# Softmax attention: row maxima of two heads at once in two row tiles, and one shared bank for all small work

### Which function is being tuned?

```python
# B = 8, S = 512, D = 256
def _L0_xattn_ref(q, k, v, kv_mask, Wq, bq, Wk, bk, Wv, bv, Wo, bo):
    qh = (q @ Wq.T + bq).reshape(B, Qlen, N_HEADS, HEAD_DIM).transpose(0, 2, 1, 3)
    kh = (k @ Wk.T + bk).reshape(B, Klen, N_HEADS, HEAD_DIM).transpose(0, 2, 1, 3)
    vh = (v @ Wv.T + bv).reshape(B, Klen, N_HEADS, HEAD_DIM).transpose(0, 2, 1, 3)
    score = jnp.einsum('bhqd,bhkd->bhqk', qh, kh) / np.sqrt(HEAD_DIM).astype(np.float32)
    score = jnp.where(kv_mask[:, None, None, :], score, jnp.float32(-10000.0))
    attn = jax.nn.softmax(score, axis=-1)
    out = jnp.einsum('bhqk,bhkd->bhqd', attn, vh)
    out = out.transpose(0, 2, 1, 3).reshape(B, Qlen, D_MODEL)
    return out @ Wo.T + bo

x = x + _L0_xattn_ref(_layernorm(x), ctx_1024, ctx_1024, mask, ...)
x = x + _L0_ffn_ref(_layernorm(x), ...)      # experts chosen by a policy on the last row of each batch
x = x + _L1_xattn_ref(_layernorm(x), ctx_1024, ctx_1024, ...)
x = x + _L1_ffn_ref(_layernorm(x), ...)
```

### Which lines change?

The heads h and h + 8 form a pair. Their maxima matmuls no longer read 97 rows each: three of the products of parts are the leading ones, and with the mask row they fill 49 rows, on partitions 0 to 48 for the first head and 64 to 112 for the second. The two matmuls go to two row tiles of TensorE and to two neighbouring PSUM banks, and one VectorE reduction over 128 x 2 x 512 gives both maxima. So the maxima leave out the three smallest products; the scores themselves keep all six (100 rows, 113 for the second half of the heads, whose gap is filled with zeros). There are two such pairs of banks where three single banks stood. The banks of ScalarE's and of VectorE's small work become one, with waits on both engines' readers. In a quad the order becomes score, pair, score, weighted values, score, pair, score; the rows of maxima move to the middle of their quad, and the second output, the second half of the value projection and the policy work of the last batch move to later quads.

```diff
-K_MAX = K_MASK + 1
-K_ALL = K_MASK + 4
-Q_PARTS = (0, 0, 0, 1, 1, 2)
-K_PARTS = (0, 1, 2, 0, 1, 0)
+Q_PARTS = (0, 0, 1, 0, 1, 2)
+K_PARTS = (0, 1, 0, 2, 1, 0)
+
+
+LEADING = 3
+PAIR_ROWS = (tuple(HD * j + (j >= LEADING) for j in range(PAIRS)),
+             tuple(HD * (j + 4) if j < LEADING else HD * (j - LEADING) for j in range(PAIRS)))
+MASK_ROW = (48, 112)
+MAX_ROWS = (slice(0, 49), slice(64, 113))
+NEG_ROW = (97, 48)
+GAP = (51, 64)
+SCORE_ROWS = (100, 113)
...
-    MX_RING = 3
+    OUT_AT = (10, 12)
+    V_AT = (11, 14)
...
-        ps_max = [ps(f"max{i}", [P, S]) for i in range(MX_RING)]
+        ps_max = [ps(f"max{i}", [P, KC, S]) for i in range(2)]
         ps_pv = ps("pv", [P, S])
-        ps_a = ps("act", [P, S])
-        ps_d = ps("dve", [P, S])
+        ps_m = ps("misc", [P, S])
...
-        POLICY_AT = (1, 2, 3, 7, 9, 10)
-
-        first_banks = (ps_a, *ps_score)
+        POLICY_AT = (1, 2, 10, 12, 13, 14)
...
+        def head_of(g, hh):
+
+            return HC * (hh % KC) + HG // KC * g + hh // KC
...
-            def maxima(b, v):
-
-                for s in range(NT):
-                    n = b * 64 + (4 * v + s)
-                    dve.wait_ge(max_ready, n + 1)
-                    nc.vector.tensor_reduce(neg_max[:, (v // HG) % 2, s, v % HG:v % HG + 1], ps_max[(4 * v + s) % MX_RING][:], AX.X,
-                                            ALU.max, negate=True).then_inc(max_read, 1)
+            def maxima(b, k):
+
+                i, t = divmod(k, NT)
+                dve.wait_ge(max_ready, b * N_PAIRS + (k + 1))
+                half = HG // KC
+                nc.vector.tensor_reduce(neg_max[:, (i // half) % 2, t, i % half:HG:half], ps_max[k % 2][:], AX.X,
+                                        ALU.max, negate=True).then_inc(max_read, 1)
...
+                    items = D_FIRST if isinstance(bb, int) and bb == 1 else D_LATER
+                    last_read = {KEYS1: "neg1", V0: "neg3" if items is D_FIRST else "out0", V1: "neg4"}.get(item)
+                    if last_read:
+                        pe.wait_ge(d_empty, d_before(bb - 1) + (items.index(last_read) + 1))
...
-            def head_scores_max(b, par, v, s):
-                n = b * 64 + (4 * v + s)
-                if v % HC == 0 and s == 0:
-                    pe.wait_ge(stacked[v // HC], b * 192 + 192)
-                if v == 0 and s == 0:
-                    pe.wait_ge(mask_landed, b * 16 + 16)
-                if 4 * v + s >= MX_RING:
-                    pe.wait_ge(max_read, n + (1 - MX_RING))
-                elif v == 0 and s == 0 and not (isinstance(b, int) and b == 0):
-                    pe.wait_ge(max_read, n)
-                nc.tensor.matmul(ps_max[(4 * v + s) % MX_RING][:], q_stack[par][0:K_MAX, v, s * P:(s + 1) * P],
-                                 k_stack[par][0:K_MAX, v, :], start=True, stop=True).then_inc(max_ready, 1)
-
-            def rows_of_maxima(b, g, d):
-                pe.wait_ge(neg_ready, b * 4 + (g + 1))
+            def pair_scores(b, par, k):
+
+                i, t = divmod(k, NT)
+                first = isinstance(b, int) and b == 0
+                if k == 0:
+                    for chunk in range(2):
+                        pe.wait_ge(stacked[chunk], b * 192 + 192)
+                    pe.wait_ge(mask_landed, b * 32 + 32)
+                if not first or k >= 2:
+                    pe.wait_ge(max_read, b * N_PAIRS + (k - 1))
+                for y in range(KC):
+                    rows, h = MAX_ROWS[y], HC * y + i
+                    mm = nc.tensor.matmul(ps_max[k % 2][:, y, :], q_stack[par][rows, h, t * P:(t + 1) * P],
+                                          k_stack[par][rows, h, :], start=True, stop=True, tile_position=(rows.start, 0))
+                mm.then_inc(max_ready, 1)
+
+            def rows_of_maxima(b, g, d, a):
+                pe.wait_ge(neg_ready, b * NG + (g + 1))
+                pe.wait_ge(a_empty, a)
                 if not (isinstance(d, int) and d == 0):
                     pe.wait_ge(d_empty, d)
...
-                nc.tensor.matmul(ps_score[hh % 2][:], k_stack[par][0:K_ALL, HG * g + hh, kc * P:(kc + 1) * P],
-                                 q_stack[par][0:K_ALL, HG * g + hh, :], start=True, stop=True).then_inc(score_ready, 1)
+                h = head_of(g, hh)
+                rows = SCORE_ROWS[h // HC]
+                nc.tensor.matmul(ps_score[hh % 2][:], k_stack[par][0:rows, h, kc * P:(kc + 1) * P],
+                                 q_stack[par][0:rows, h, :], start=True, stop=True).then_inc(score_ready, 1)
...
-                    v = u + MX_LEAD
-                    for half in range(2):
-                        for s in (2 * half, 2 * half + 1):
-                            scores(b, par, u, s)
-                            if v < H:
-                                head_scores_max(b, par, v, s)
-                            elif not last:
-                                head_scores_max(b + 1, 1 - par, v - H, s)
-                        if half == 0 and u >= PV_LAG:
-                            weighted_values(b, par, u - PV_LAG)
-                        elif half == 0 and not first:
-                            weighted_values(b - 1, 1 - par, QUADS + u - PV_LAG)
+                    emptied = b * A_ITEMS + A_ITEMS
+
+                    def pair(k):
+                        if k < N_PAIRS:
+                            pair_scores(b, par, k)
+                        elif not last:
+                            pair_scores(b + 1, 1 - par, k - N_PAIRS)
+
+                    scores(b, par, u, 0)
+                    pair(2 * (u + MX_LEAD))
+                    scores(b, par, u, 1)
+                    if u >= PV_LAG:
+                        weighted_values(b, par, u - PV_LAG)
+                    elif not first:
+                        weighted_values(b - 1, 1 - par, QUADS + u - PV_LAG)
+                    if u % 4 == 1 and u < 12:
+                        rows_of_maxima(b, u // 4 + 1, d_item(b, first, f"neg{u // 4 + 1}"),
+                                       emptied if last else emptied + {1: KEYS1, 5: V0, 9: V0}[u])
+                    if u == 13 and not last:
+                        rows_of_maxima(b + 1, 0, d_item(b, first, "neg4"), emptied + V1)
+                    scores(b, par, u, 2)
+                    pair(2 * (u + MX_LEAD) + 1)
+                    scores(b, par, u, 3)
                     if not last:
                         if u in (0, 1):
                             project(b + 1, u)
@@ -796,24 +846,20 @@
                             transpose_x(b + 1, 1)
                         if u in (3, 4):
                             project(b + 1, u - 1)
-                        if u in (11, 12):
-                            v_tiles(b + 1, u - 11)
-                    if u % 4 == 1 and u < 12:
-                        rows_of_maxima(b, u // 4 + 1, d_item(b, first, f"neg{u // 4 + 1}"))
-                    if u == 13 and not last:
-                        rows_of_maxima(b + 1, 0, d_item(b, first, "neg4"))
                     if not first:
                         if u in (7, 8):
-                            spread_denominators(b - 1, u - 7, d_item(b, first, f"rden{u - 7}"))
-                        if u in (10, 11):
-                            output(b - 1, u - 10, d_item(b, first, f"out{u - 10}"))
+                            spread_denominators(b - 1, u - 7, d_item(b, first, f"rden{u - 7}"), emptied if last else emptied + V0)
+                        if u in OUT_AT:
+                            t = OUT_AT.index(u)
+                            output(b - 1, t, d_item(b, first, f"out{t}"), emptied if last else emptied + (V0, V1)[t])
+                    if not last and u in V_AT:
+                        v_tiles(b + 1, V_AT.index(u))
                     if last:
-                        if u == 0:
-                            pe.wait_ge(a_empty, B * A_ITEMS)
-                        if u in (2, 4, 6, 9):
-                            ffn.policy_matmul(pe, 0, (2, 4, 6, 9).index(u))
-                        if u == 14:
+                        if u == 9:
                             pe.wait_ge(max_read, A_MAXIMA)
+                        if u in (9, 10, 11, 14):
+                            ffn.policy_matmul(pe, 0, (9, 10, 11, 14).index(u))
+                        if u == 15:
                             ffn.transpose_x(pe, 0)
 
```

More of the change, by code:

```diff
@@ L167, in d_item, with d_before @@
             return (b - 1) * len(D_LATER) + (1 + len(D_FIRST) + D_LATER.index(name))
-        POLICY_AT = (1, 2, 3, 7, 9, 10)
-        first_banks = (ps_a, *ps_score)
+        POLICY_AT = (1, 2, 10, 12, 13, 14)
+        first_banks = (ps_m, *ps_score)
         def bank_of(bb, item):
-            return first_banks[item % len(first_banks)] if isinstance(bb, int) and bb == 0 else ps_a
+            return first_banks[item % len(first_banks)] if isinstance(bb, int) and bb == 0 else ps_m
+        def d_before(b):
```

(80 more changed lines are left out.)

64 lines of the change are left out of this document (31 added, 33 removed).

### What does the profiler show before the change?

How to read it: one execution, slowest core, us unless ns; L and a number is a source line. 1 busy time by engine, 2 the same in 40 slices (tenths; PEclk the granted TensorE clock), 3 DMA queues, 4 the chain that set the end, 5 groups by cost and what they waited for, 6 DMA issues and landing times. The chain is left out here.

```text
span 1737.3 us, 23207 instructions
## 1 busy us (share of the span) xinstructions
PE 1492.1 (86%) x6938; PEld 697.7 (40%) x6938; DVE 892.3 (51%) x2063; ACT 802.4 (46%) x1455; POOL 483.9 (28%) x463
## 2 busy tenths in 40 slices
PE   4999998988999899997798989989993159999994
PEld 1232332323233235553233333333332037887773
DVE  3878777787677745424234424424325732223194
ACT  1465555555554652322776757756780022112250
POOL 3213112031211013331232112212111034555564
PEclk8799999999898999999899989998996579999997
DMA  8636253361525121121577337436345003445552
GB/s 140 134 53 82 44 75 56 51 81 32 72 49 55 24 60 49 52 85 32 66 85 109 57 54 109 64 46 97 46 76 173 6 31 106 110 112 138 145 185 78
DMA packets 130831, 135.52 MB, mean 78 GB/s; under 512 B 20575, under 2 KB 118247, under 8 KB 130727
## 3 DMA queue, kind: packets, MB, share of 16 engines
q1 hardware_dynamic: 121798, 120.33, 37.8%
q0 software_dynamic: 7920, 13.12, 3.5%
q10 hardware_dynamic: 1008, 0.92, 0.2%
HBM read 54.61 MB, written 24.64 MB: 46 GB/s over the span
## 5 line engine op out<-in xcount | busy, mean ns | idle before, releaser
L513 DVE TENSOR_REDUCE a_neg_max<-a_max 128x1 f32<-128x512 f32 x512 | 325.2, 681 | 103.0 <-PE a_max L696 96.9
L347 ACT ACTIVATE arena<-a_score 128x512 f32<-128x512 f32 x512 | 281.0, 598 | 206.1 <-PE a_score L717 199.5
L1438 ACT ACTIVATE c_probs<-c_score 128x512 f32<-128x512 f32 x512 | 269.1, 617 | 97.2 <-PE c_score L1716 79.2
L696 PE MATMUL a_max<-a_k_stack,a_q_stack 97*128 97x512 bf16 x512 | 208.7, 410 | 31.3 <-DVE a_neg_max L513 16.5
L717 PE MATMUL a_score<-a_q_stack,a_k_stack 100*128 100x512 bf16 x512 | 202.8, 400 | 20.4 <-DMA a_q_stack<-a_neg_rows 12.7
L1716 PE MATMUL c_score<-c_q_stack,c_k_stack 96*128 96x512 bf16 x512 | 159.6, 396 | 25.1 <-issue 14.6
L2563 PE MATMUL e_ps_y<-d_w,e_hT 128*128 128x256 f32 x640 | 143.1, 385 | 5.6 <-DVE e_y L2454 4.7
L731 PE MATMUL a_pv<-arena,a_v_ones 128*32 128x512 f32 x1024 | 146.1, 645 | 0.2 <-ACT a_sums L328 0.2
L1730 PE MATMUL c_pv<-c_probs,arena 128*32 128x512 f32 x1024 | 143.1, 633 | 0.0
L2548 PE MATMUL e_ps_h<-e_xT,d_w 128*128 128x320 f32 x512 | 141.8, 438 | 0.5 <-ACT e_xT L2334 0.5
L2341 ACT ACTIVATE e_hT<-e_ps_h,d_b 128x640 f32<-128x640 f32 x64 | 50.7, 793 | 192.6 <-PE e_ps_h L2548 192.6
(11 more groups left out here) (351 smaller groups left out, 2046.9 us busy)
## 6 DMA issues: line engine op xcount, KB each, us to landing
d_w<-mw SPq DMA_DIRECT2D x16, 1024.0 KB, 7.3
a_k_stack<-a_parts SPq DMA_DIRECT2D x96, 128.0 KB, 4.3
a_q_stack<-a_parts SPq DMA_DIRECT2D x96, 128.0 KB, 6.2
c_k_stack<-c_parts SPq DMA_DIRECT2D x96, 128.0 KB, 5.6
c_q_stack<-c_parts SPq DMA_DIRECT2D x96, 128.0 KB, 7.5
a_q_stack<-fw SPq DMA_DIRECT2D x16, 512.0 KB, 4.3
a_ctxT<-ctxT SPq DMA_DIRECT2D x8, 512.0 KB, 3.7
a_values<-a_sums SPq DMA_DIRECT2D x128, 32.0 KB, 2.0
```

The source lines that it names most:

```text
L347: nc.scalar.activation(probs[:, kc, hh, :], ps_score[hh % 2][:], ACT.Exp, scale=SCALE).then_inc(probs_ready, 1)
L513: nc.vector.tensor_reduce(neg_max[:, (v // HG) % 2, s, v % HG:v % HG + 1], ps_max[(4 * v + s) % MX_RING][:], AX.X, ALU.max, negate=True).t ...
L696: nc.tensor.matmul(ps_max[(4 * v + s) % MX_RING][:], q_stack[par][0:K_MAX, v, s * P:(s + 1) * P], k_stack[par][0:K_MAX, v, :], start=True, ...
L1438: nc.scalar.activation(probs[:, kc, hh, :], ps_score[hh][:], ACT.Sigmoid, scale=SCALE).then_inc(probs_ready, 1)
```

### How long did it take before?

| what | value |
|---|---|
| median of 3 runs | 1729.13 us (1727.73 to 1736.02) |
| the profiled execution: time, span | 1739.08 us, 1737.3 us |
| PE busy over the span | 1492.1 us (86%) |
| DVE busy | 892.3 us (51%) |
| ACT busy | 802.4 us (46%) |
| mean granted clock of TensorE | 0.92 |
| in two stretches, 180 to 230 and 330 to 380 us: PE / DVE / ACT busy | 46.77 / 40.37 / 30.80 and 46.88 / 40.73 / 31.00 us of 50 |
| first and last maxima matmul | 39.6 and 609.3 us |

### What was predicted before the run?

The prediction took TensorE to be the bound where the change acts. From 1729 us it took 45 for the row tiles and added 14 for the shared bank and 6 for start and end: 1704 us, range 1684 to 1724.

### Faster or slower?

Run time went up by 4.6%.

The changed kernel takes 1809.01 us (median of 4 runs, 1804.0 to 1817.68) against 1728.43 us before: a ratio of 1.0455, 95% interval 1.0415 to 1.0494. It is 81 us slower where 25 us faster was forecast. The profiled execution of before lay 10.7 us above its median, so the two traces differ by 70.5 us only (spans 1737.3 and 1807.8 us).

What follows compares the result with a forecast made beforehand.

Steps and rivals of the forecast that it cites:

- Two row tiles at once take 0.46 us of TensorE's work from a quad, 45 us in all: Maxima pairs run at once, saving 0.46 us a quad, half that in quads without other work; 45 us in all.
- The shared bank costs 2 us a batch, 14 us: Second key projection waits for VectorE's copy of the maxima rows: 2 us in each of seven batches, 14 us.
- 3 us at the start and 3 us at the end: First pair needs both chunks stacked, about 3 us; policy work moved back at the stage's end, 3 us more.
- VectorE stays behind TensorE: VectorE's reductions, 2.7 us a quad against TensorE's 3.11; one reduction of 1024 columns saves one fixed cost of two.
- The strongest way to be slower: Row tiles of 49 rows don't run at once, leaving only the serialised bank: about 1745 us; slower given chance 0.09.

Runs made afterwards that it cites:

- the kernel with all tiled matmuls together: Changed kernel with each quad reordered to score, score, pair, weighted values, pair, score, score; same instructions: 1817.71 us, 1.0513 of before.

### Why was the prediction wrong?

**Main cause.** The time went up because freeing banks for the pairs of maxima put ScalarE's and VectorE's small work into one bank. Put into the kernel before by itself, with the waits and later places that it needs, that bank takes 1773.5 us, 43 of the 81 us. The second part is the store of the maxima rows by two DMAs: by itself in the kernel before it takes 1749.7 us, 19 us. A start 8.4 us later (first maxima matmul at 47.98 us, not 39.59) makes 43 + 19 + 8 = 70 of 81 us, if the parts simply add; the other 11 us were not isolated. Against all this stood no gain: without its row tiles the changed kernel took 1800.1 us, no more than the 1809.0 us with them. In the traces these 9 us go with the clock: with row tiles TensorE stayed at half clock for longer after the wait for the maxima rows in three of six batches. Why is open.

**Two row tiles at once take 0.46 us of TensorE's work from a quad, 45 us in all.** That the tiles run at once held; that this saves TensorE's time is the step that failed. The tiles overlap: busy time of the maxima matmuls fell from 208.7 to 108.4 us. But ahead of a change between full array and tiles a slot is 0.1 us longer (0.32 us, not 0.22), and the new order has a pair between two scores: 0.32 + 0.32 us where a score and two maxima matmuls had 3 x 0.22. A quad with a projection took 4.55 us, 4.57 before. The gain of 45 us was none. The prediction had looked at row-tiled matmuls that stood among themselves. The row that priced the passage was in the trace of the kernel before: the maxima matmul ahead of the weighted values, which use column tiles, held its slot from 120.79 to 121.10 us. The Trainium skill, page "TensorEngine Tiling (Array Packing)", section "Key Properties", says "Changing tiling mode (not just tile) drains the TensorE". The traces agree in that each change shows: the slot ahead of it is 0.1 us longer, from full array to row tiles, back, and from row to column tiles.

**The shared bank costs 2 us a batch, 14 us.** The place was right, the size was not, and it was not the only place. In the second quad of a batch the changed kernel lost 3.9 us against before, and TensorE stood still for 4.58 us in the batch shown. The copy it waits for stands behind two reductions, the centring and a part in VectorE's order. With the copy moved ahead of the second reduction the kernel took 1787.2 us, 22 us less. The estimate also left out what comes after a wait: the projection then ran at half clock (granted 0.50), 3.78 us instead of 1.92. And it left out that the value projection, moved later, stands ahead of the next batch's store in ScalarE's order, so that the batch's first score waited 0.85 us for its maxima rows; before it did not wait.

**3 us at the start and 3 us at the end.** The first maxima matmul came 8.4 us later, since a pair needs the stacks of both chunks. At the end, TensorE waited 5.75 us for the denominators of the last batch, not 0.76. The policy's choice waits for the maxima banks, the expert weights for the choice, and SyncE sends the denominators behind the weights. The expert matmuls after it ran at half clock, 9.15 us instead of 7.13.

**Left out of the sum.** The two heads of a pair have their maxima rows on different partitions, so each store became two DMAs. The second costs ScalarE's queue 0.75 us, and both land among the twelve stack DMAs of the next batch; the first score of the third group of heads was released 8.1 us after the issue, 6.5 us before. Scores waited 30.7 us in total for these rows, 12.7 us before.

**VectorE stays behind TensorE.** This held: 1219 ns for 1024 columns against twice 681, and longer waits for TensorE.

**The strongest way to be slower.** The forecast put it down to row tiles that would not run at once, which would leave the serialised bank, 1745 us. They ran at once, and it was slower by far more. The serialised bank, which stands in that figure at 16 us, was the main cause alone at 43.

### What carries over to other kernels?

Price a tiled matmul by its slot among its neighbours: with two short tiled matmuls between two full-array ones, both passages cost what the overlap gains. When two engines' banks are merged to free one, walk each reader's own program order: the writer now waits for whatever stands ahead of that read, and here each long stop of TensorE was followed by a stretch at half clock. Count DMAs whose landing starts the next group of work, and what else is in flight when they are issued.

### What did the runs show of the hardware that was not expected?

- A slot of a 512-column bf16 matmul is 0.22 us between equals and 0.32 us ahead of a change of layout: full array to row tiles, row tiles to full array, row tiles to column tiles (in the kernel with all tiled matmuls together, 125.34 to 125.66 us).
- After TensorE's waits of 3.5 to 5.8 us the granted clock was 0.50 (232.30 to 236.10 us, 265.50 to 267.00, 714.00 to 717.60), and a score matmul took 0.60 us instead of 0.39; over 130 to 580 us the mean granted clock (1.0 is 2.4 GHz, 0.5 is 1.2 GHz) was 0.90 after and 0.95 before.
- The same 12 rows by two small DMAs instead of one, in each of the 32 groups of heads, cost the whole kernel 19 us, 1.1%. From issue to the score released, two took 4.2 us alone and 8.1 us among twelve 128 KB DMAs.
